# A bias moved from TensorE's out projection to a GpSimd addition in the stage before

### Which function is being tuned?

```python
xn = _layernorm(x)
x = x + _L1_attn_ref(xn, gamma, w_qkv, w_out) + _L1_ffn_ref(xn, weight, alpha, bias)

def _L1_attn_ref(x, gamma, w_qkv, w_out):
    ...                                   # rms norm, 16 heads of 64, softmax
    return out @ w_out

def _L1_ffn_ref(input, weight, alpha, bias):
    w_eff = ternary_quantize(weight) * alpha
    return einsum('bsd,od->bso', input, w_eff) + bias
```

### Which lines change?

The bias is loaded once as f32, broadcast to 128 partitions, in the combination's buffers. After VectorE's last addition to a tile, GpSimd adds the bias to it in place, and the store waits for GpSimd (`o_fb`) and no longer for VectorE (`v_ff`). GpSimd waits for the bias's load ahead of its first gather, and adds the bias of tile n-9 after the gathers of tile n. The ninth matmul of each out fill is gone, and so are the bias's split in two parts and its two small loads at the start.

```diff
@@ alloc
-    g("fb", [128, 1024], BF16)
...
+            r("fb", [128, 1024], F32)
@@ pool_combine
+    def bias(n):
+
+        e.wait_ge(K.v_ff, n + 1)
+        e.tensor_tensor(out=K.x1r[:, n % 8, :], in0=K.x1r[:, n % 8, :], in1=K.fb[:], op=ALU.add).then_inc(K.o_fb, 1)
+
+    e.wait_ge(K.fb_in, 16)
     for n in range(NT):
         if n >= YR:
             e.wait_ge(K.v_cb, n - YR + 1)
...
+        if n >= 9:
+            bias(n - 9)
+    for n in range(NT - 9, NT):
+        bias(n)
@@ sp_combine
     def store(n):
-        e.wait_ge(K.v_ff, n + 1)
+        e.wait_ge(K.o_fb, n + 1)
...
     for n in range(YR):
         load(n)
+    e.dma_start(out=K.fb[:], in_=K.fbias[:].to_broadcast([128, 1024])).then_inc(K.fb_in, 16)
@@ pe_attn, fill
             for kg in range(G):
                 heads = ...
-                e.matmul(out=bank, lhsT=heads, rhs=K.wo_b[:, kg, at], start=(kg == 0), stop=False)
-            m = e.matmul(out=bank, lhsT=K.onesb[:], rhs=K.fb[:, at], start=False, stop=True)
+                m = e.matmul(out=bank, lhsT=heads, rhs=K.wo_b[:, kg, at], start=(kg == 0), stop=(kg == G - 1))
```

More of the change, by code:

```diff
@@ L165, in alloc @@
                 r = lambda n, s, dt: tile(s4, "right", n, s, dt)
-                r("bst", [3, 1024], F32)
-                r("bhl", [3, 2, 1024], BF16)
+                r("bst", [2, 1024], F32)
+                r("bhl", [2, 2, 1024], BF16)
     with contextlib.ExitStack() as s2:
@@ L221, in alloc @@
         p("wv_b", [128, 2, G, 256], BF16)
-    D.update(sems(nc, st, "fence iot vset prm prmp wq_in wff_in wcast brx_in bs_in b_lo ws_ok"))
+    D.update(sems(nc, st, "fence iot vset prm prmp wq_in wff_in wcast brx_in bs_in fb_in b_lo ws_ok"))
     D.update(sems(nc, st, "v_mv a_sd v_nb a_xn p_tn a_tn p_g v_es a_es v_ml v_gm p_gt a_gt p_rk v_pos v_tok i_zero i_sc i_in v_rt"))
@@ L226, in alloc @@
     D.update(sems(nc, st, "p_y a_y p_tg v_tg wf_in v_ab p_ab v_te a_wg"))
-    D.update(sems(nc, st, "a_u v_cb v_st a_sq v_sp a_xr p_tx a_tx p_ff v_ff"))
+    D.update(sems(nc, st, "a_u o_fb v_cb v_st a_sq v_sp a_xr p_tx a_tx p_ff v_ff"))
     D.update(sems(nc, st, "w_o o_one v_one ohl_in p_fill v_fill p_sim a_ex p_av v_raw v_rec o_oh v_sq v_prod a_lnc a_cb"))
@@ L284, in dve_setup @@
     e.memset(K.gT[:], 0.5)
-    e.memset(K.fb[:], 0.0)
     e.memset(K.cbias[:, 0:1], 1e-5)
@@ L302, in dve_setup @@
     e.memset(K.selw[:, :, 4:5], 1.0)
-    e.wait_ge(K.bs_in, 32)
+    e.wait_ge(K.bs_in, 16)
     e.tensor_copy(out=K.bhl[:, 0, :], in_=K.bst[:])
@@ L314, in sp_norm @@
     e.dma_start(out=K.bst[0:2, :], in_=K.bs[:]).then_inc(K.bs_in, 16)
-    e.dma_start(out=K.bst[2:3, :], in_=K.fbias[:]).then_inc(K.bs_in, 16)
     e.wait_ge(K.v_tok, 1)
@@ L330, in sp_norm @@
             for i in range(2):
-                e.dma_start(out=K.brx[16 + 2 * i:18 + 2 * i, :], in_=K.bhl[0:2, i, :]).then_inc(K.b_lo, 16)
-                e.dma_start(out=K.fb[i:i + 1, :], in_=K.bhl[2:3, i, :]).then_inc(K.b_lo, 16)
+                e.dma_start(out=K.brx[16 + 2 * i:18 + 2 * i, :], in_=K.bhl[:, i, :]).then_inc(K.b_lo, 16)
     for n in range(NT - XR, NT):
@@ L453, in dve_route @@
     sm, e16 = K.sm, K.e16
-    e.wait_ge(K.b_lo, 64)
+    e.wait_ge(K.b_lo, 32)
     e.wait_ge(K.p_g, 1)
```

### What does the profiler show before the change?

How to read it: one execution, slowest core, us unless ns; L and a number is a source line. 1 busy time by engine, 2 the same in 40 slices (tenths; PEclk the granted TensorE clock), 3 DMA queues, 4 the chain that set the end, 5 groups by cost and what they waited for, 6 DMA issues and landing times.

```text
span 2671.0 us, 45581 instructions; the slowest of 8 cores (2636.5 to 2671.0 us)
## 1 busy us (share of the span) xinstructions
PE 2250.7 (84%) x14306; PEld 1145.3 (43%) x14306; DVE 1233.2 (46%) x2398; ACT 1538.6 (58%) x1587; POOL 527.3 (20%) x494
## 2 busy tenths in 40 slices
PE   0227968999748889837789999999999999999999
PEld 0123434444324445413354444444445555555457
DVE  3344333333312321159965555555555555555634
ACT  1444313333102223245529999999998888888972
POOL 2332111111024434333301111111111111111110
PEclk9998989999979999979999999999999999999999
DMA  9657988774297888668733121212122232221235
GB/s 194 222 209 79 119 152 140 135 142 112 103 310 267 263 290 199 200 216 262 255 111 67 46 54 39 55 46 53 40 53 70 62 82 56 80 68 52 72 109 194
DMA packets 165199, 352.40 MB, mean 132 GB/s; under 512 B 60759, under 2 KB 77143, under 8 KB 161134
## 3 DMA queue, kind: packets, MB, share of 16 engines
q1 hardware_dynamic: 113774, 197.30, 24.1%
q0 software_dynamic: 36224, 124.93, 23.8%
q10 hardware_dynamic: 14976, 27.27, 2.7%
HBM read 396.56 MB, written 123.81 MB: 195 GB/s over the span
## 4 chain that ended last, share of the span: by engine, by line
PE 69%; DMA 12%; DVE 7%; issue 3%; ACT 3%; DVEq 3%; SPq 1%; POOL 1%; another core or an unknown queue 0%; ACTq 0%; POOLq 0%
PE pbH L1201 15%; PE pbH L1189 10%; PE pbH L1150 9%; PE pbH L761 7%; DMA wsl<-wb,widx 6%; DMA xt<-x 5%; PE pbH L1174 5%; PE pbH L572 4%; PE pbH L1162 4%; PE pbH L612 4%; PE pbH L601 4%; PE pbH L616 2%; ACT sexp L1254 1%; DVE x1r L911 1%; PE pbH L1154 1%
## 5 line engine op out<-in xcount | busy, mean ns | idle before, releaser
L1254 ACT ACTIVATE sexp<-pbH,ebs 128x1024 bf16<-128x1024 f32 x1024 | 1072.2, 1115 | 166.4 <-PE pbH L1189 138.4
L1201 PE MATMUL pbH<-sexp,va 128*128 128x512 bf16 x2048 | 526.0, 379 | 1.3 <-DVE raw L1325 1.0
L761 PE MATMUL pbH<-wsl,xgT 128*128 128x512 bf16 x1280 | 306.9, 396 | 61.5 <-DMA wsl<-wb,widx 54.2
L1189 PE MATMUL pbH<-qx,kx 64*128 64x512 bf16 x2048 | 316.0, 381 | 15.6 <-ACT sexp L1254 14.2
L774 ACT CAST yb<-pbH 128x1024 bf16<-128x1024 f32 x80 | 81.0, 1012 | 332.4 <-PE pbH L761 300.9
L1150 PE MATMUL pbH<-xn,wqk_b 128*128 128x256 bf16 x2048 | 268.7, 275 | 2.8 <-SPq L239 2.2
L1201 PEld LDWEIGHTS pbH<-sexp,va 128*128 128x128 bf16 x2048 | 193.5, 98 | 144.2 <-issue 12.1
L1330 DVE RECIPROCAL rec<-rec 128x128 f32<-128x128 f32 x256 | 241.0, 943 | 7.6 <-DMA rec<-raw 7.5
L1150 PEld LDWEIGHTS pbH<-xn,wqk_b 128*128 128x128 bf16 x2048 | 180.7, 98 | 119.5 <-issue 100.1
L761 PEld LDWEIGHTS pbH<-wsl,xgT 128*128 128x128 bf16 x1280 | 125.7, 101 | 210.1 <-issue 87.9
L797 DVE COPY xgT<-pbH 128x1024 bf16<-128x1024 bf16 x80 | 55.3, 691 | 323.0 <-PE pbH L748 296.1
(11 more groups left out here) (197 smaller groups left out, 2671.5 us busy)
## 6 DMA issues: line engine op xcount, KB each, us to landing
xt<-x SPq DMA_DIRECT2D x64, 512.0 KB, 6.1
wb<-Wr POOLq DMA_DIRECT2D x16, 2048.0 KB
yd<-yb ACTq DMA_DIRECT2D x80, 256.0 KB
x1d<-xt SPq DMA_DIRECT2D x32, 512.0 KB, 4.1
x1p<-x1d SPq DMA_DIRECT2D x32, 512.0 KB
x1f<-x1r SPq DMA_DIRECT2D x32, 512.0 KB, 4.4
xr<-x1f SPq DMA_DIRECT2D x64, 256.0 KB
rec<-raw SPq DMA_DIRECT2D x128, 128.0 KB, 2.2
```

The source lines that it names most:

```text
L761: m = e.matmul(out=K.pb[2 * (i % 2) + half][:], lhsT=K.xgT[:, i % 4, kg, :], rhs=K.wsl[:, i % NS, kg * 1024 + half * 512:kg * 1024 + half ...
L1189: m = e.matmul(out=K.pb[2 * (t % 3) + half][:], lhsT=K.kx[rows, u % 2, lay, jb * 128:(jb + 1) * 128], rhs=K.qx[rows, u % 2, lay, c * TC:(c ...
L1201: m = e.matmul(out=K.pb[6][:], lhsT=K.va[:, (u // 2) % 2, jb, u % 2, 64 * h:64 * h + 128], rhs=K.sexp[:, t % 4, half * 512:half * 512 + 51 ...
L1254: e.activation(out=K.sexp[:, t % 4, :], in_=K.pbH[t % 3][:, 0:1024], func=AF.Exp, bias=K.ebs[:, u % 2, 4 * h + c:4 * h + c + 1]).then_inc( ...
```

### How long did it take before?

| | us |
|---|---|
| median of 3 runs | 2677.42 |
| the profiled execution's own time | 2673.14 |
| its span (slowest core) | 2671.0 |
| the cores' spans | 2636.5 to 2671.0 |
| TensorE busy | 2250.7 (84%) |
| ScalarE busy | 1538.6 (58%) |
| VectorE busy | 1233.2 (46%) |
| GpSimd busy | 527.3 (20%) |

### What was predicted before the run?

VectorE was taken to set the combination's pace, and TensorE to carry the chain in the rounds with output fills and the tail. Sum: -12 + 6 + 2.5 + 35 = about +31 us on a base near 2675: 2706 us, range 2680 to 2732.

### What happened to the run time?

Change in run time: +1.7%.

The changed kernel takes 2719.83 us (median of 6 runs) against 2671.95 us before: the ratio is 1.0168, with a 95% interval of 1.0153 to 1.0183, which is 45 us more (41 to 49). One of the six runs on either side was far slower (2852.58 and 2933.30 us) and the ratio is taken from the others, so it is not the quotient of the two medians. That is slower, inside 2%. Forecast were 2706 us and a range of 2680 to 2732 us.

A forecast was written before the change was run, and what follows sets the result against it.

The forecast's parts named there:

- The hold-up: Middle of the combination: GpSimd additions block VectorE's two-SBUF-tile additions, 2.5 us a pair, 35 us over 14 pairs.
- nearly full: Combination: tokens come 5.86 us apart, read as VectorE having almost no idle time.
- the half: Combination: estimate that 2.5 us of GpSimd's 5 us per pair of tokens blocks VectorE.
- What was removed: Rounds with output fills and tail: 128 bias products leave TensorE, 14 us together, counted as 12 us saved.
- The start: Combination's start: first gather waits for the bias behind four residual loads, first addition some 6 us late.
- The end: Fence after the combination: waits for one more GpSimd addition after the last VectorE instruction, 2.5 us.
- nothing held up: Combination: GpSimd's additions block VectorE not at all; kernel ends near 2671 us, not slower.
- all of it held up: Combination: each GpSimd addition blocks VectorE throughout, 70 us, kernel 2741 us; slower by over 2% had chance 0.16.

### Why was the prediction right?

**The main cause.** The kernel lost 45 us (ratio 1.0168), although the bias products left the out projection, because the second GpSimd addition of each pair of tiles ran beside the small instructions in which VectorE works out the pair's factors (the scales), and held up a product of 128 x 2 elements there: 2.72 us median in place of 0.16. Over 16 pairs that product and the small TENSOR_SCALAR behind it took 37.3 us more. In the same stretch VectorE waited for no gather, load or store, so late transfers are not the cause. Three runs show the hold-up. With the addition cut to 8 columns and every wait kept, the product was back at 0.16 us and the kernel at 2671.3 us, ratio 1.0017. With the full additions moved beside VectorE's statistics and ternary additions, the product took 0.67 us and the kernel 2685.2 us, ratio 1.0058. With GpSimd filling a scratch tile with zeros for as long, and reading almost nothing, the product was free, but the TENSOR_SCALAR behind it took 2.0 us mean in place of 0.17, and the kernel took 2709.9 us.

**The hold-up (forecast 35 us, measured 35.8).** In the kernel before, VectorE's products of two SBUF tiles, 292 ns long, sometimes took 1293; the prediction took this for a hold-up by GpSimd's reading, and assumed that half of GpSimd's 5 us a pair would strike. Mechanism and size held (from VectorE's first to its 32nd addition the combination took 217.5 us in place of 181.7); the victim did not. Named were the large additions of two tiles; these kept 1.23 us throughout. The victim was the product of 128 x 2 elements in the scales. Beside a large VectorE addition that was already running, the GpSimd addition was the longer one (2.67 us in place of 2.35); where GpSimd's start was clearly ahead, the product ran to the end of GpSimd's addition, though it takes 0.16 us alone. That GpSimd's additions can hide beside the statistics and the ternary additions, as the prediction said, came out: moved there, they lengthened this stretch by 7.2 us. VectorE was called nearly full on the tiles' spacing of 5.86 us alone; the trace before has it busy for 177.3 of the 204 us from 1160 to 1364. The hold-up therefore follows from the schedule: the gathers, issued between the two additions of a pair, put the second one at the start of the scales. That about half of GpSimd's time struck (37.3 of 78.5 us) is luck: the half was a guess from no row, and it came out because in most pairs one addition of two met the product.

The section "Who interferes with whom" of the Trainium skill's page "SBUF — State Buffer" says that a VectorE instruction with two SBUF inputs contends with a GpSimd instruction that reads SBUF and not with one that only writes, and that VectorE instructions in a two-port mode, which it says tensor_scalar can enter, contend with GpSimd; whoever issues first has the port for its whole instruction. The traces here agree: beside a memset that GpSimd had started before, the two-tile product took 0.16 us and the TENSOR_SCALAR 1.02 in place of 0.17, up to the memset's end.

**What was removed (forecast 12 us, measured 10.3).** The chain's share of the 128 products, 14 us, was cut to 12 as ScalarE is close behind, a reason that no run tried. The attention shrank by 10.3 us. Some of the rest was given back at its start: behind the long fence, after 9.4 us without a matmul, TensorE ran its first 6 us at a granted clock of 0.50, which is 1.2 GHz (0.72 in the same stretch before, behind 2.2 us without a matmul). With the last two tiles left without a bias, and 2.2 us without a matmul again, the clock there was 1.00, 2.4 GHz, and the attention took 12.8 us less than before. Why it was 0.72 and not 1.00 in the kernel before is not shown.

**The start (forecast 6 us, measured 7.8).** From the blocks' last eviction to the first addition it took 30.6 us in place of 22.8. GpSimd's first gather waited for the bias, whose load is queued behind four residual loads, as forecast. With that wait moved behind the gathers, it was back at 22.2 us.

**The end (forecast 2.5 us, measured 10.7).** From the 32nd addition to the attention's first matmul it took 31.3 us in place of 20.6. This is the term that was mis-sized: it makes 8.2 of the 13 us by which the four measured terms together, 44 us, lie above the forecast of 31. Counted was one more GpSimd addition ahead of the fence. Left out were 5.5 us that pass between the end of GpSimd's last addition and the fence's release, the same behind an addition of 8 columns as behind one of 1024; and 3.1 us by which the last pair's scales were held up, there by two additions in a row. With the last two tiles left without a bias, so that GpSimd was done early, the gap from the last ternary addition to the first matmul fell from 8.0 to 0.8 us, as before.

The forecast's other two outcomes, nothing held up (2671 us) and all of it held up (2741 us), are excluded by the changed kernel's own rows: in most pairs GpSimd's first addition cost VectorE nothing and the second its whole length.

### What carries over to other kernels?

Work moved to an idle GpSimd is not free while VectorE sets the pace: look in the timeline at what VectorE does in the moment in which the GpSimd operation will run, the smallest instructions on the critical path included, and place it beside instructions that keep their length next to it. Here these were the statistics and the additions with one tile in PSUM: the same 32 additions cost the combination's middle 35.8 us in one place and 7.2 in another. Let GpSimd's last operation, however short, end well ahead of a fence (8.8 us ahead cost nothing here), and put a wait for a late load at its first use and not at the head of the queue.

### What did the runs show of the hardware?

- A VectorE product of two SBUF tiles of 128 x 2 elements, 0.16 us alone, took up to 5.0 us beside two GpSimd additions back to back, while reciprocals and statistics beside such additions kept their length (0.15 and 0.69 us).
- GpSimd's memset of SBUF held up VectorE's TENSOR_SCALAR on 128 x 2 elements (2.33 us in place of 0.21) but not a product of two SBUF tiles (0.16 us).
- From the end of GpSimd's last addition to the release of a fence that drains it 5.5 us passed (behind an addition of 0.20 us as behind one of 2.34) in all runs but the one in which GpSimd was done 8.8 us early; which part of the drain takes them was not tried.
